# Norm 1 kept transposed: means spread by TensorE, its factor applied at the copies out of PSUM, and the fill written out

### What is the reference?

```python
def layernorm(x):                       # over the features, eps 1e-5
    return (x - mean(x)) / sqrt(var(x) + 1e-5)

h = maximum(layernorm(x), 0)
deg = sum(adj, -1)
agg = (adj @ h) / maximum(deg, 1e-6)
x = x + relu(concat([h, agg]) @ W.T)    # W is 256 x 512: a self part and a neighbour part

h = maximum(layernorm(x), 0)
q, k, v = heads(h @ Wq.T + bq), heads(h @ Wk.T + bk), heads(h @ Wv.T + bv)
scores = (q @ k.T) * 32 ** -0.5 * (adj + adj)
x = x + merge(softmax(scores) @ v) @ Wo.T + bo
```

### What was edited?

The host also passes `xt`, x with the features on the partitions (256 KB per element, loaded ahead). For the first four elements the row means come from a matmul of `xt` with a matrix of 1/256; for all others TensorE transposes the mean column of `mv1`, broadcast to 128 columns, two instructions per element. VectorE subtracts the means from `xt` in place, and `h1t` is split from there, unscaled. The factor `rstd1` enters at the copies of the two products out of PSUM, which are now made in halves. `y1` is gone. The negative iterations are replaced by a `fill()` written out for every engine, with its own order of loads, products and PSUM banks; the weights are split in smaller pieces. In the loop the remainder of the neighbour input moves from place g = 3 to g = 4 of VectorE's list, and the load of x goes behind those of `xt` and `adjt`.

```diff
-WARM_FIRST, WARM_PRODUCT, WARM_SECOND = 11, 5, 6
+WARM_FIRST, WARM_MEANS, WARM_NEIGHBOURS, WARM_QUERIES = 10, 6, 5, 4
...
 TensorE
+            def first_means(m):
...
+                for c in range(T):
+                    last = mm(front_bank("mean", m)[:, 0, :], mean_of_rows[:, :], xt_sb[m[1] % 2][:, c, :],
+                              start=(c == 0), stop=(c == T - 1))
+                last.then_inc(s_row_mean, 1)
+
+            def means(m):
+
+                wait_count(pe, s_mv1, m, 1, 1)
+                wait_count(pe, s_h2t_lo, shifted(m, -2), 1, 1)
+                for t in range(T):
+                    last = nc.tensor.transpose(front_bank("mean", m)[:, 0, t * P:t * P + P],
+                                               mv1[:, t, 0:1].to_broadcast([P, P]), ident[:, :])
+                last.then_inc(s_row_mean, 1)
+
+            def fill():
+
+                pe.wait_ge(s_ident, 2)
+                warm(WARM_FIRST)
+                first_means(number(0))
+                warm(WARM_MEANS)
+                first_means(number(1))
+                neighbour_input(number(0))
+                self_product(number(0))
+                warm(WARM_NEIGHBOURS)
+                neighbours(number(0))
+                neighbour_input(number(1))
+                self_product(number(1))
+                first_means(number(2))
+                neighbours(number(1))
+                second_norm_transposed(number(0))
+                output_bias()
+                warm(WARM_QUERIES)
+                queries(number(0))
+                keys(number(0))
+                neighbour_input(number(2))
+                self_product(number(2))
+                first_means(number(3))
+                values(number(0))
+                neighbours(number(2))
+                second_norm_transposed(number(1))
+                scores(number(0), 0)
...
                     if g == 6 and there(i, 4):
...
-                        wait_count(pe, s_y1, m, 1, 1)
...
-                        transposed(ps_front[2], y1).then_inc(s_y1t, 1)
...
+                        means(shifted(i, 4))
...
 ScalarE
+            def self_copy(m):
...
+                wait_count(act, s_rstd1, m, 1, 1)
+                for t in range(T):
+                    last = nc.scalar.activation(self_part[:, t, :], front_bank("self", m)[:, t, :], ACT.Identity,
+                                                scale=rstd1[:, t:t + 1])
+                last.then_inc(s_self_copied, 1)
+
+            def neighbour_input_hi(m):
...
+                wait_count(act, s_rstd1, m, 1, 1)
+                for t in range(T):
+                    last = nc.scalar.activation(nbr_in[0][:, t, :], front_bank("nbr_in", m)[:, t, :], ACT.Identity,
+                                                scale=rstd1[:, t:t + 1])
+                last.then_inc(s_nbr_in_hi, 1)
...
+            def first_norm_hi(m):
+
+                wait_count(act, s_centred, m, 1, 1)
...
+                nc.scalar.activation(h1t[0][:, :, :], xt_sb[m[1] % 2][:, :, :], ACT.Relu)\
+                  .then_inc(s_h1t_hi, 1)
...
 VectorE
+            def centre(m):
+
+                wait_count(dve, s_row_mean, m, 1, 1)
+                wait_dma(dve, s_xt, m)
+                v.tensor_tensor(xt_sb[m[1] % 2][:, :, :], xt_sb[m[1] % 2][:, :, :],
+                                front_bank("mean", m)[:, 0, :].unsqueeze(1).to_broadcast([P, T, N]), ALU.subtract)\
+                 .then_inc(s_centred, 1)
...
+            def neighbour_input_lo(m):
+
+                wait_count(dve, s_nbr_in_hi, m, 1, 1)
+                for t in range(T):
+                    last = v.scalar_tensor_tensor(nbr_in[1][:, t, :], front_bank("nbr_in", m)[:, t, :], rstd1[:, t:t + 1],
+                                                  f32(nbr_in[0][:, t, :]), ALU.mult, ALU.subtract)
+                last.then_inc(s_nbr_in_lo, 1)
...
-                    if g == 3 and there(i, 3):
-                        m = shifted(i, 3)
-
-                        wait_count(dve, s_nbr_in_hi, m, 1, 1)
-                        v.tensor_tensor(nbr_in[1][:, :, :], ps_front[1][:, :, :], f32(nbr_in[0][:, :, :]), ALU.subtract)\
-                         .then_inc(s_nbr_in_lo, 1)
...
+                    if g == 4 and there(i, 3):
+                        neighbour_input_lo(shifted(i, 3))
...
-                        normalised(y1, x_sb[m[1] % 2], mv1, rstd1).then_inc(s_y1, 1)
...
+                    if g == 6 and there(i, 4):
+                        centre(shifted(i, 4))
...
                     if g == 7 and there(i, 4):
...
+                        first_norm_lo(shifted(i, 4))
```

More of the change, by code:

```diff
@@ L121, in build @@
         rstd1, rstd2 = sb("rstd1", [P, T]), sb("rstd2", [P, T])
-        y1, y2 = sb("y1", [P, T, F]), sb("y2", [P, T, F])
+        y2 = sb("y2", [P, T, F])
+        xt_sb = [sb(f"xt_sb{p}", [P, T, N]) for p in range(2)]
         at = (sb("at_hi", [P, T, N], F32R), sb("at_lo", [P, T, N], F32R))
@@ L210, in run @@
             last_pair = (B - 2 - AHEAD) // 2
-            for c in range(-AHEAD, 2 * FIRST_PAIR):
+            for c in range(2 * FIRST_PAIR):
                 iteration((0, c))
@@ L217, in run, with number, front_bank, load_weights @@
                 iteration((0, c))
+        def number(c):
+            return (0, c)
+        def front_bank(kind, m):
+            early_banks = {("nbr", 0): ps_s[0], ("nbr", 1): ps_s[1],
+                           ("q", 0): ps_s[0], ("q", 1): ps_ctx,
+                           ("y2t", 0): ps_t[0], ("y2t", 1): ps_t[0],
+                           ("mean", 1): ps_t[0], ("mean", 3): ps_t[1]}
+            usual = {"self": 0, "v": 0, "out": 0, "nbr_in": 1, "nbr": 1, "q": 1, "k": 2, "y2t": 2, "mean": 2}
+            if isinstance(m[0], int) and (kind, m[1]) in early_banks:
+                return early_banks[kind, m[1]]
+            return ps_front[usual[kind]]
         @block.sync
         def _(sp):
[L221 to L233, removed]
+            def load_weights(sem, *parts):
+                for dst, src in parts:
+                    sp.dma_start(dst, src).then_inc(sem, 16)
             def stack(m, g):
@@ new lines, in load_adjt, with load_x, copy_mask @@
+            def load_adjt(m):
+                wait_count(sp, s_at_lo, m, 1, -1)
+                pass_waits(sp, s_passed)
+                sp.dma_start(adjt_sb[m[1] % 2][:, :, :], batch_of(adjt, m)).then_inc(s_adjt[m[1] % 2], 16)
+            def load_x(m):
+                wait_count(sp, s_x1, m, 1, -1)
+                pass_waits(sp, s_passed)
+                sp.dma_start(x_sb[m[1] % 2][:, :, :], batch_of(x, m)).then_inc(s_x[m[1] % 2], 16)
+            def copy_mask(m):
+                wait_dma(sp, s_adjq, m)
+                pass_waits(sp, s_passed)
+                wait_count(sp, s_masked, m, H, -H)
+                pass_waits(sp, s_passed)
+                sp.dma_start(mask[m[1] % 2][:, :, :], adjq_sb[m[1] % 2][:, :, :]).then_inc(s_mask[m[1] % 2], 16)
@@ new lines, in stacks @@
+            def stacks(m):
+                wait_count(sp, s_scores, m, H, -H)
+                pass_waits(sp, s_passed)
+                for s_part in (s_q_hi, s_q_lo, s_k_hi, s_k_lo):
+                    wait_count(sp, s_part, m, 1, 1)
+                    pass_waits(sp, s_passed)
+                for j in range(G):
+                    stack(m, j)
+            def fill():
+                load_xt(number(0))
+                load_weights(s_w_nbr, (w_raw[:, W0 + T:WQ, :], w0[:, T:, :]))
+                load_x(number(0))
+                load_adjt(number(0))
+                load_weights(s_w_self, (w_raw[:, W0:W0 + T, :], w0[:, :T, :]))
+                load_xt(number(1))
+                load_adjq(number(0))
+                load_x(number(1))
+                load_weights(s_w_qk, (w_raw[:, WQ:WQ + T, :], wq), (w_raw[:, WK:WK + T, :], wk))
+                load_adjt(number(1))
+                load_adjq(number(1))
+                load_weights(s_bv, (bv_sb[:, :], bv))
+                load_weights(s_w_vo, (w_raw[:, WV:WV + T, :], wv), (w_raw[:, WO:WO + T, :], wo), (bo_row[:, :], bo))
+                load_weights(s_bqk, (bq_sb[:, :], bq), (bk_sb[:, :], bk))
+                load_xt(number(2))
+                copy_mask(number(0))
+                load_adjt(number(2))
+                load_xt(number(3))
+                copy_mask(number(1))
+                load_adjq(number(2))
+                load_x(number(2))
+                load_adjt(number(3))
+                load_x(number(3))
+                stacks(number(0))
@@ L257, in iteration @@
                 if there(i, 4):
[L258 to L271, removed]
-                if there(i, 1):
[L273 to L281, removed]
-                if there(i, 2):
[L283 to L289, removed]
+                    load_xt(shifted(i, 4))
+                    load_adjt(shifted(i, 4))
+                    load_x(shifted(i, 4))
+                if there(i, 1):
+                    stacks(shifted(i, 1))
+                if there(i, 2):
```

(243 more changed lines are left out.)

338 lines of the change are left out of this document (120 added, 218 removed).

### What did one profiled run look like?

One profiled execution on the slowest core, in us unless ns is written; L12 is line 12 of the kernel. 1 busy time (PEld: TensorE's weight loads), 2 busy tenths in 40 slices (PEclk: granted clock), 3 DMA queues, 4 the chain that ended last, 5 costly groups with the idle time before them and its releaser, 6 DMA issues.

```text
span 630.4 us, 21351 instructions
## 1 busy us (share of the span) xinstructions
PE 605.4 (96%) x5554; PEld 563.7 (89%) x5554; DVE 536.5 (85%) x2149; ACT 534.0 (85%) x1606; POOL 457.6 (73%) x1000
## 2 busy tenths in 40 slices
PE   7688999999999999999999999999999999999986
PEld 6587899999999999999999999999999999998764
DVE  4778899898998888899888899998889899897762
ACT  3237999888989898898989888998988898988994
POOL 3336887877777787777778777777787877776672
PEclk8989999999999999999999999999999999999989
DMA  5146566666665565666555665655566665544550
GB/s 200 68 98 179 143 175 154 174 153 154 177 155 148 152 167 150 166 167 157 151 150 158 157 175 150 165 150 151 152 169 161 152 166 155 152 120 124 135 118 35
DMA packets 50997, 94.30 MB, mean 150 GB/s; under 512 B 9233, under 2 KB 9234, under 8 KB 50962
## 3 DMA queue, kind: packets, MB, share of 16 engines
q1 hardware_dynamic: 50962, 93.89, 57.2%
HBM read 26.74 MB, written 8.39 MB: 56 GB/s over the span
## 4 chain that ended last, share of the span: by engine, by line
PE 87%; DVE 4%; ACT 4%; issue 2%; SPq 1%; DMA 1%; POOL 1%; POOLq 0%; DVEq 0%; ACTq 0%
PE ps_front L304 48%; PE ps_t L313 17%; PE ps_s L331 9%; PE ps_ctx L353 9%; PE ps_front L313 4%; ACT probs L491 2%; SPq L238 1%; DVE y L611 1%; DVE stats L595 0%; DMA adjq_sb<-adjq 0%; POOL probs L804 0%; DMA mask<-adjq_sb 0%; DVE ctxt_lo L743 0%; DVE masked L624 0%; DVE nbr_in_lo L717 0%
## 5 line engine op out<-in xcount | busy, mean ns | idle before, releaser
L804 POOL TENSOR_SCALAR probs<-probs,inv_sum 128x256 f32<-128x256 f32 x512 | 243.3, 488 | 34.6 <-DVE inv_sum L634 34.3
L491 ACT ACTIVATE probs<-masked,neg_max 128x256 f32<-128x256 f32 x512 | 258.1, 516 | 4.6 <-POOL neg_max L795 4.2
L624 DVE CUSTOM_DVE_ANT_0 masked<-ps_s,mask 128x256 f32<-128x256 f32 x512 | 194.5, 418 | 34.9 <-PE ps_s L331 31.2
L313 PE MATMUL ps_t<-ident,probs 128*128 128x128 f32 x1024 | 134.9, 274 | 1.9 <-ACT attn_t_last L506 1.0
L313 PEld LDWEIGHTS ps_t<-ident,probs 128*128 128x128 f32 x1024 | 116.3, 141 | 3.3 <-POOL probs L804 2.4
L331 PE MATMUL ps_s<-kq_stack 96*128 96x256 f32 x512 | 114.8, 306 | 2.6 <-DMA kq_stack<-kq 1.9
L795 POOL TENSOR_SCALAR neg_max<-row_max 128x2 f32<-128x2 f32 x256 | 56.1, 223 | 74.5 <-DVE row_max L624 42.1
L491 ACT ACTIVATION_READ_ACCUMULATOR probs<-masked,neg_max 128x1 f32 x512 | 105.6, 206 | 0.0
L506 ACT ACTIVATE attn_t_first<-ps_t 128x512 f32<-128x512 f32 x128 | 75.8, 592 | 33.6 <-PE ps_t L313 33.6
L331 PEld LDWEIGHTS ps_s<-kq_stack 96*128 96x128 f32 x512 | 78.4, 191 | 4.6 <-DVE row_max L624 3.3
L506 ACT ACTIVATE attn_t_last<-ps_t 128x512 f32<-128x512 f32 x128 | 78.3, 613 | 0.5 <-PE ps_t L313 0.5
(11 more groups left out here) (78 smaller groups left out, 1564.1 us busy)
## 6 DMA issues: line engine op xcount, KB each, us to landing
kq_stack<-kq SPq DMA_DIRECT2D x384, 128.0 KB, 2.4
x_sb<-x SPq DMA_DIRECT2D x32, 256.0 KB, 2.7
adjt_sb<-adjt SPq DMA_DIRECT2D x32, 256.0 KB, 2.8
adjq_sb<-adjq SPq DMA_DIRECT2D x32, 256.0 KB, 2.7
mask<-adjq_sb SPq DMA_DIRECT2D x32, 256.0 KB, 2.3
out<-out_sb SPq DMA_DIRECT2D x32, 256.0 KB, 2.7
w_raw<-w SPq DMA_DIRECT2D x2, 256.0 KB, 3.5
w_raw<-wq SPq DMA_DIRECT2D x1, 256.0 KB, 4.8
```

Source lines behind the costliest of these rows:

```text
L313: last = nc.tensor.transpose(dst[:, f, t * P:t * P + P], src[:, t, f * P:f * P + P], ident[:, :])
L491: last = nc.scalar.activation(probs[p][:, t, :], masked[p][:, t, :], ACT.Exp, bias=neg_max[:, p, t:t + 1], scale=SCALE2, accum_out=row_sum ...
L624: last = v.tensor_tensor_reduce(out=masked[p][:, t, :], in0=ps_s[g % 2][:, t, :], in1=mask[m][:, t, :], scale=1.0, scalar=LOWEST, op0=ALU. ...
L804: last = gp.tensor_scalar(probs[p][:, t, :], probs[p][:, t, :], inv_sum[:, p, t:t + 1], 0.0, ALU.mult, ALU.add)
```

### What were the times without the change?

| | |
|---|---|
| median of 3 runs | 631.06 us (629.89 to 631.44) |
| the profiled execution | 632.49 us, its span 630.4 us |
| granted TensorE clock, mean | 0.992 |
| TensorE matmul busy | 605.4 us (96%) |
| TensorE weight load busy | 563.7 us (89%) |
| VectorE busy | 536.5 us (85%) |
| ScalarE busy | 534.0 us (85%) |
| GpSimd busy | 457.6 us (73%) |

### What was expected?

The prediction took TensorE to bound the loop and VectorE's work to limit the fill. From 631 us it took 4 for the loop (about 5 saved, 1 given back) and 7 for the fill: 620 us, range 613 to 628.

### What happened to the run time?

New time over old: 1.0338, so slower.

The changed kernel took 652.64 us (651.39 to 653.68), the kernel before in the same runs 631.25 us (629.89 to 632.6). The ratio is 1.0338, 95% interval 1.0307 to 1.0369: slower by 3.4%, where 620 us had been forecast. The profiled execution took 651.39 us, its span is 649.6 us.

A forecast was written before the change was run, and what follows sets the result against it.

The forecast's parts named there:

- TensorE as the bound of the loop: In the loop: TensorE sets the pace, busy for the whole 180 us from 120 to 300 us; VectorE and ScalarE 163 each.
- two transposes fewer: In the loop: four TensorE transposes per element become two, saving 0.18 us each element, about 5 us over 28 elements.
- The other engines: In the loop: ScalarE gets 0.62 us more per element, going from 90% to about 94% busy; VectorE changes little.
- 1 us of small waits in all: In the loop: 1 us given back for small waits, leaving about 4 us gained.
- 0.31 us a copy: ScalarE's copies of self product and neighbour input: whole 629 ns, a half with per-partition operand 470, so 0.31 us more each.
- The fill: Before the loop: first scores start near 38 us instead of 45.29, so 7 us gained.
- 31 us of work for VectorE: In the fill: VectorE's own work ahead of the first scores, estimated at about 31 us, becomes the limit.
- The waits for the remainder of the neighbour input, which were to be hidden: In the fill: neighbour-input copies hide behind the self product, where each of three elements waited a little over 1 us.
- The way to the slower side: Longer ScalarE copies and VectorE waiting for means: 0.62 us per period against 0.18 saved, 12 us lost, fill gains 3; 640 us; slower 0.08.

### Why was the prediction wrong?

**The main cause, which the prediction did not have.** The new use of norm 1's factor made its single small buffer, 128 x 2 values, live from GpSimd's write for one element to VectorE's last read in the next turn. GpSimd works in order and stood 1.96 us per element in front of the write; the row maxima of the next attention head stood behind it, and so did ScalarE's exponentials. The interval between outputs went from 18.26 to 19.01 us, 20.3 us over 27 of them. With a second buffer for the factor, which lets GpSimd wait for the readers of one element earlier, and nothing else changed, the kernel took 622.51 us, 30.1 us less than the 652.64 of the changed one. The kernel before, given only that wait and the later place of the remainder, took 646.56 us against 631.02; given only the wait 631.39, and only the later place 634.42, both against 632.18. So it takes both the wait and the late place of what is waited for to make the loss.

**TensorE as the bound of the loop, with two transposes fewer worth 0.18 us per element and 5 us in all.** Sound as long as TensorE sets the pace, and it no longer did: TensorE had 16% of the chain that ended last. With the second buffer it has 86%, and the interval is 18.01 us, 0.26 below the 18.27 of before (26 intervals each); so the saving is real and larger than forecast. In the chain that ended last the four transposes of the kernel before take 0.44 us, not 0.36, and the two of the kernel with the second buffer 0.22:

```profile
311.94 0.44 PE ps_front L313 x4
```

```profile
310.55 0.22 PE ps_front L513 x2
```

**The other engines: ScalarE with 0.62 us more per element, 1 us of small waits in all.** This is the step that failed: priced at 1 us, the waits cost 27.3 us in the loop, where 27 intervals took 513.2 us against 485.9 with the second buffer. It treated the change of the other engines as a change of load and read the price from busy shares; the diff also had two new waits of GpSimd in `first_factor`, and the remainder moved behind the masked scores of a head. The load itself was harmless: with the second buffer ScalarE is busy for 170.23 of 180 us while TensorE does 1700 matmuls in them, and the copies in halves alone, without a factor, put into the kernel before, gave 632.05 us against 631.02 (ratio 1.0015, 0.9997 to 1.0034), though they add only 0.14 us per element where the changed kernel adds 0.41. It was also priced too high, 0.31 us a copy from two times 470 ns. In the timeline two halves take 0.84 us together where the whole took 0.61 to 0.63, so 0.2 us more:

```profile
294.56 0.84 ACT L649 ACTIVATE self_part<-ps_front,rstd 128x256 f32<-128x256 f32 x2
```

Two of 481 ns in 0.84 us overlap by 0.12 us. The Trainium skill, "ScalarE: Activation LUTs", in the section "What ACT_TABLE_LOAD costs", says that back-to-back ACTIVATEs overlap by about 93 ns. The 0.12 us of the trace is a little above that.

**The fill, 7 us gained, from the first scores near 38 us.** The scores started at 34.78 us, better than forecast and 10.5 us ahead of the 45.29 of before. The 38 us rested on 31 us of work for VectorE, a term that no run shows: VectorE was busy for 26.32 us of the first 34.78. The waits for the remainder of the neighbour input, which were to be hidden, had been 1.43, 1.27 and 0.67 us, not over 1 us each; one of 0.78 us stayed. The time was not kept: the first transposes of the attention start 7.1 us earlier, the first output 2.7 us earlier. In the changed kernel TensorE's timeline has

```profile
34.78 0.50 PE L379 MATMUL ps_s<-kq_stack 96*128 96x256 f32 x2 [0.35 <-DMA kq_stack<-kq]
36.65 0.51 PE L379 MATMUL ps_s<-kq_stack 96*128 96x256 f32 x2 [1.37 <-DMA kq_stack<-kq]
38.75 0.59 PE L379 MATMUL ps_s<-kq_stack 96*128 96x256 f32 x2 [1.59 <-DMA kq_stack<-kq]
48.39 1.04 PE L361 MATMUL ps_t<-ident,probs 128*128 128x128 f32 x8
```

against, in the kernel before,

```profile
55.51 0.71 PE L313 MATMUL ps_t<-ident,probs 128*128 128x128 f32 x5
```

and the stretches of the changed kernel read as follows: busy us (instructions) of TensorE's matmuls, its weight loads, VectorE, ScalarE and GpSimd, then the granted clock, the DMA share and GB/s.

```profile
34.00:38.00 4.00, 1.44 (x8) 0.79 (x6) 3.84 (x13) 1.11 (x2) 1.04 (x3) 1.00 0.89 196
38.00:42.00 4.00, 3.25 (x16) 3.28 (x17) 3.29 (x15) 2.18 (x9) 0.54 (x2) 0.62 0.95 237
...
50.00:54.00 4.00, 1.51 (x9) 1.31 (x10) 3.81 (x20) 2.06 (x6) 1.28 (x5) 0.83 0.92 206
54.00:58.00 4.00, 4.00 (x20) 4.00 (x20) 2.40 (x11) 1.94 (x6) 3.83 (x10) 0.50 0.68 150
```

A stretch of the kernel before at full clock:

```profile
50.00:54.00 4.00, 4.00 (x37) 4.00 (x36) 2.73 (x13) 2.59 (x9) 3.06 (x7) 1.00 0.54 187
```

The first scores meet loads of the stacked keys and queries that come one after another; TensorE is busy for 1.44 and 1.51 of 4 us in two stretches, while VectorE is busy for 3.84 and 3.81. The clock that follows is 0.62 and 0.50, its lower level of 1.2 GHz (full is 2.4 GHz) for all of the last stretch, with 20 matmuls in it where the kernel before does 37 in one of the same length. The step that failed here is the equation of the time of the first scores with the gain of the fill. How the 7.8 us between 10.5 and 2.7 us divide among the loads, VectorE's work and the clock was not tried. With the second buffer the first output comes at 78.58 us, 3.3 us ahead, so the GpSimd wait has little part in it.

**The way to the slower side, 0.62 us of longer copies and a VectorE that waits for the means, 640 us.** The side was right, by another mechanism. VectorE's centring has only 0.9 us of waits for the means in the loop of the whole run.

```profile
L805 DVE TENSOR_TENSOR xt_sb<-xt_sb,ps_front 128x512 f32<-128x512 f32 x30 | 20.5, 682 | 0.9 <-PE ps_front L513 0.9
```

Without the wait the number would have come out nearly right by luck: 620 was forecast and the kernel with the second buffer took 622.51 us, but its loop gained 7.0 us over the 27 intervals where 4 were forecast, and its fill 3.3 us where 7 were.

### What carries over to other kernels?

When a value is consumed later than before, ask how long its buffer now lives, and which in-order engine has to wait before writing the next one; then look at what stands behind that write in the engine's list. In this kernel a wait of 1.00 us cost 0.14 us per turn and one of 1.96 us 1.07 us (18.15 and 19.09 us in the loop against 18.01, where the wait is 0.27 us): a wait that fits the slack hides, so a wait and a move can each be nearly free and expensive together, as here. A small tile is cheap to double, and busy shares do not show such a wait; the list of waits by line does, and the share of the pacing engine in the chain that ended last shows that there is one.

### What did the runs show of the hardware?

A ScalarE copy of half a tile (128 x 256) out of PSUM took 404 and 426 ns on average without a factor (function Copy) and 481 and 464 ns with a per-partition one (function Identity), 38 to 77 ns more. A transpose with the mean column broadcast to 128 columns as input took 278 ns on average, as the transposes of the attention probabilities do in the same kernel (277 ns).

```profile
L513 PE MATMUL ps_front<-ident,mv 128*128 128x128 f32 x56 | 10.9, 278 | 0.0
```
